# Query and key up-projections of one tile of tokens as a pair of 64-row matmuls, in a fused attention and feed-forward block

### What does this kernel compute?

```python
h = _layernorm(x, axis=-1) * (1 + ca) + sa
c_q = h @ W_dq                  # 256 -> 64
Q = (c_q @ W_uq).reshape(Bx, Sx, 16, 16)      # 64 -> 256
c_kv = h @ W_dkv
K = (c_kv @ W_uk).reshape(Bx, Sx, 16, 16)     # 64 -> 256
V = (c_kv @ W_uv).reshape(Bx, Sx, 16, 16)
scores = jnp.einsum('bqhd,bkhd->bhqk', Q, K) / 4
attn = softmax(where(causal, scores, -inf))
out = jnp.einsum('bhqk,bkhd->bqhd', attn, V).reshape(Bx, Sx, 256)
x = x + ga * (out @ W_o)
h = _layernorm(x, axis=-1) * (1 + cb) + sb
x = x + gb * (((h @ W1.T) + b1) @ W2.T + b2)
```

### What does the change do?

Query and key up-projection of the same tokens and heads become one issue of two matmuls. Each takes only the 64 partitions of its latents and weights, rows 0 to 63 and rows 64 to 127 of the array, and each writes its own bank. TensorE waits for both banks ahead of the first matmul, and nothing is issued at the key task's own place. The table puts the two tasks of a pair into the same slot: 20, 20, 22, 22 in place of 18, 19, 20, 22, and 26, 26, 28, 28 in place of 26, 27, 28, 29. The fills of the zero halves of `wuq` and `wuk` go away. What ScalarE and GpSimd do with the results stays.

```diff
@@ -92,11 +92,11 @@
     place("pre", (10, 11, 13, 14), LN1_T)
     place("pre", (15, 16), DOWN)
-    place("pre", (18, 19, 20, 22), UPS[0])
+    place("pre", (20, 20, 22, 22), UPS[0])
     ATTN_SLOTS = (12, 17, 23, 24)
     NORM_SLOTS = ((7, 8, 9, 10), (26, 27, 28, 29))
     place("post", ATTN_SLOTS, ATTN_OUT)
-    place("pre", (26, 27, 28, 29), UPS[1])
+    place("pre", (26, 26, 28, 28), UPS[1])
     place("post", (30, 31, 32, 34), LN2_T)
@@ -872,8 +872,6 @@
-            nc.vector.memset(wuq[DC:2 * DC, :], 0.0).then_inc(s["dve_const"], 1)
-            nc.vector.memset(wuk[0:DC, :], 0.0).then_inc(s["dve_const"], 1)
             nc.vector.memset(wuv[0:DC, :], 0.0).then_inc(s["dve_const"], 1)
@@ -1187,12 +1185,14 @@
-            pe.wait_ge(s["dve_const"], 3)
+            pe.wait_ge(s["dve_const"], 1)
             pe.wait_ge(s["loaded_w"], 16 * 9)
 
             def task_in(phase, b, task, batch):
 
                 name, i = task[0], task[-1]
+                if name == "up" and task[2] == 1:
+                    return
                 sc_ = scratch(phase, b, task)
@@ -1226,9 +1226,16 @@
                 elif name == "up":
-                    _, t, w, _ = task
-                    last = mm(sc_, (wuq, wuk)[w][:, t * P:(t + 1) * P], cqT[:, i * NQ:(i + 1) * NQ],
-                              start=True, stop=True)
+                    t = task[1]
+                    other = ("up", t, 1, i)
+                    if not on_side(phase):
+                        leave_ring(pe, ("task", b, other))
+                    elif phase.at[other] >= SIDE_BANKS:
+                        pe.wait_ge(*taken(phase, phase.tasks[phase.at[other] - SIDE_BANKS]))
+                    mm(sc_, wuq[0:DC, t * P:(t + 1) * P], cqT[0:DC, i * NQ:(i + 1) * NQ],
+                       start=True, stop=True).then_inc(s["scratch_ready"], 1)
+                    last = mm(scratch(phase, b, other), wuk[DC:2 * DC, t * P:(t + 1) * P],
+                              cqT[DC:2 * DC, i * NQ:(i + 1) * NQ], start=True, stop=True)
```

### Where does the old version spend its time?

One profiled execution on the slowest core, in us unless ns is written; L12 is line 12 of the kernel. 1 busy time (PEld: TensorE's weight loads), 2 busy tenths in 40 slices (PEclk: granted clock), 3 DMA queues, 4 the chain that ended last, 5 costly groups with the idle time before them and its releaser, 6 DMA issues.

```text
span 1393.3 us, 25005 instructions
## 1 busy us (share of the span) xinstructions
PE 1306.3 (94%) x8744; PEld 639.0 (46%) x8744; DVE 1016.9 (73%) x3176; ACT 821.0 (59%) x1226; POOL 322.5 (23%) x307
## 2 busy tenths in 40 slices
PE   5679989999999999999999999999999999999996
PEld 4124335443554445544454435544355444544455
DVE  3777767876877778777787767787778777878724
ACT  4127756667547576566666665475755667645660
POOL 1300520126001360016301251013600145010202
PEclk9679989999999999999999999999999999999999
DMA  4770386508662195614665077631866238550141
GB/s 107 171 122 32 86 154 132 120 2 152 148 150 71 51 165 126 141 40 99 141 150 103 29 135 165 130 93 41 158 142 123 59 77 146 122 117 32 18 125 43
DMA packets 100220, 146.80 MB, mean 105 GB/s; under 512 B 18051, under 2 KB 55619, under 8 KB 100095
## 3 DMA queue, kind: packets, MB, share of 16 engines
q1 hardware_dynamic: 100095, 145.20, 49.1%
HBM read 101.26 MB, written 34.62 MB: 98 GB/s over the span
## 4 chain that ended last, share of the span: by engine, by line
PE 70%; DVE 15%; ACT 5%; issue 4%; DMA 2%; SPq 2%; POOL 1%; ACTq 0%; DVEq 0%; POOLq 0%
PE u L1332 16%; PE sm L1299 15%; PE st L1316 13%; DVE sm L949 5%; PE sm L1230 4%; PE sm L1272 4%; PE sm L1251 4%; PE sm L1277 4%; PE st L1314 3%; DVE mx L953 3%; PE sm L1227 2%; PE sm L1223 2%; PE sm L1234 2%; ACT prob L847 1%; ACT xn L824 1%
## 5 line engine op out<-in xcount | busy, mean ns | idle before, releaser
L847 ACT ACTIVATE prob<-st 128x1024 f32<-128x1024 f32 (+3 forms) x768 | 584.8, 811 | 324.1 <-PE st L1316 321.0
L949 DVE CUSTOM_DVE_ANT_0 sm<-sm,mask_qk 128x128 f32<-128x128 f32 (+3 forms) x1024 | 480.7, 513 | 166.8 <-PE sm L1299 162.9
L1299 PE MATMUL sm<-ks,qs 96*128 96x512 bf16 (+3 forms) x1536 | 451.6, 337 | 27.4 <-DVE mx L949 10.4
L1316 PE MATMUL st<-qs,ks 99*128 99x512 bf16 (+3 forms) x1536 | 408.5, 329 | 1.8 <-ACT prob L847 1.1
L953 DVE TENSOR_REDUCE mx<-sm 128x1 f32<-128x512 f32 x512 | 333.2, 685 | 56.9 <-PE sm L1299 54.5
L1332 PE MATMUL u<-prob,vs 128*32 128x512 f32 (+3 forms) x3072 | 328.7, 501 | 8.7 <-ACT us L835 8.3
L1299 PEld LDWEIGHTS sm<-ks,qs 96*128 96x128 bf16 x1536 | 139.7, 98 | 296.1 <-issue 80.0
L1314 PE MATMUL st<-mask_kq,ident_b 128*128 128x128 bf16 x1024 | 205.7, 221 | 17.1 <-DMA qs<-mrow 12.1
L1316 PEld LDWEIGHTS st<-qs,ks 99*128 99x128 bf16 x1536 | 148.5, 99 | 120.9 <-ACT prob L847 20.2
L688 POOL TENSOR_TENSOR rstd<-var,half 128x8 f32<-128x8 f32 x15 | 24.6, 1642 | 591.7 <-DVE var L934 591.7
L949 DVE DVE_READ_ACCUMULATOR2_ANT mx<- 128x1 f32 x1024 | 142.6, 139 | 0.0
(11 more groups left out here) (139 smaller groups left out, 998.7 us busy)
## 6 DMA issues: line engine op xcount, KB each, us to landing
qs<-parts_scratch SPq DMA_DIRECT2D x186, 128.0 KB, 4.7
ks<-parts_scratch SPq DMA_DIRECT2D x186, 128.0 KB, 7.3
parts_scratch<-parts SPq DMA_DIRECT2D x30, 768.0 KB, 5.9
w<-L_ffn_W_dram SPq DMA_DIRECT2D x16, 1024.0 KB, 5.4
uc<-us SPq DMA_DIRECT2D x124, 64.0 KB, 2.4
xa<-L_attn_x_dram SPq DMA_DIRECT2D x7, 1024.0 KB, 5.7
w<-L_attn_x_dram SPq DMA_DIRECT2D x7, 1024.0 KB, 6.2
w<-inv_scratch SPq DMA_DIRECT2D x14, 512.0 KB
```

The costliest lines, as they stand in the source:

```text
L847: nc.scalar.activation(prob[:, n % 2, 2 * pair:2 * pair + 2, q0:NQ], st[:, pair, :, q0:NQ], ACT.Exp, scale=SCALE).then_inc(s["exped"], 1)
L949: last = nc.vector.tensor_tensor_reduce(out=scores, in0=scores, in1=mask_qk[:, NQ - w:NQ], scale=1.0, scalar=LOWEST, op0=ALU.add, op1=ALU. ...
L1299: last = mm(bank[:, j * w:(j + 1) * w], qs[0:ROWS, h, qb * P:(qb + 1) * P], ks[0:ROWS, h, k0:k0 + w], start=True, stop=True)
L1316: last = mm(st[:, pair, j, q0:NQ], ks[:, h, kb * P:(kb + 1) * P], qs[:, h, qh * NQ + q0:(qh + 1) * NQ], start=not diagonal, stop=True, ski ...
```

### How long did it take before?

| | |
|---|---|
| time, median of 3 runs | 1399.06 us (1388.55 to 1400.47) |
| profiled execution, its own time | 1394.97 us |
| span in the profile | 1393.3 us |
| TensorE matmul busy | 1306.3 us, 94% |
| VectorE busy | 1016.9 us, 73% |
| ScalarE busy | 821.0 us, 59% |
| GpSimd busy | 322.5 us, 23% |
| chain that ended last, by engine | PE 70%, DVE 15%, ACT 5%, issue 4% |
| of it, the up-projections (L1230) | 4% |

### Faster or slower?

The kernel now needs 2.2% more time.

The changed kernel takes 1427.87 us (median; 1422.06 to 1430.2) against 1396.86 us (1388.55 to 1400.47) for the kernel before in the same comparison: 1.0224 times as long, 95% interval 1.0167 to 1.0281. It is 31 us slower where 12 us less were forecast.

What follows compares the result with a forecast made beforehand. The prediction took TensorE to bound the kernel, with 70% of the chain of waits. 20 us saved by the pairs less 8 us given back made 12 us, from 1399 to 1387 us, between 1374 and 1402.

Steps and rivals of the forecast that it cites:

- The gain: Up-projections on TensorE: a pair costs 1.10 us instead of 1.72, saving 0.62 in each of 32 pairs, 20 us.
- The loss: Behind a pair, ScalarE empties two banks of a ring of three in turn: 0.3 us lost in 28 pairs, 8 us.
- The share of the maxima: The pair's slot gets a larger share of the maxima for a shrunken TensorE time; no size of its own.
- The two float32 passes of both products: In a pair on TensorE: if the first product's passes must end before the second starts, it saves 0.43 us, 14 in all.
- way to the slower side: Whole extra ScalarE emptying waited for, 28 times 1.1 = 31 us, array gives 14: about 1416 us; slower by over 1%: 0.12.
- a gain of 14 us: Array's saving over 32 pairs if float32 passes limit the sharing, 0.43 us a pair; used in the 1416 us case.
- the removed fills: Fills of the zero halves of the weights, short and at the start; no size given.

### Why was the prediction wrong?

**The gain: the products were read as being on the path, and in a pair they are not.** The prediction took 0.62 us off for each of 32 pairs, 20 us, because the chain of waits went through the up-projections of the kernel before. The pair did become as short as forecast: 1.10 us on the chain, where one product took 0.86 before. But the max tiles (score tiles for VectorE's row maxima) that follow a pair wait for ScalarE, which empties the two banks one after the other, four readings of 0.5 to 0.6 us. The key's product has the whole emptying of the query's bank as slack, whether it is shared or not. With the pair put back on 128 rows, one product after the other, a batch whose granted clock stayed at 1.00 (2.4 GHz, "full clock" below) took 165.8 us against 166.0 with the sharing, and in both it is 3.28 us from the start of a pair to its second bank being empty. TensorE's wait for ScalarE ahead of the max tiles was 1.2 us in such a batch without the sharing and 4.0 us with it, so that about what the array saved in its four pairs, four times 0.62 us, was waited for. The 20 us were worth nothing. The Trainium skill states in "TensorEngine Tiling (Array Packing)", section "PSUM Bottleneck", that tiling speeds up the products and not the emptying of their banks. The traces agree, with these 3.28 us.

**The loss: far too small, and the larger part of it at another wait.** The prediction gave 0.3 us back for each of 28 pairs, 8 us in all, because ScalarE empties two banks of a ring of three one after the other behind a pair. A batch at full clock lost 3.4 us, 162.6 to 166.0. That is a net loss of 0.85 us for each of its four pairs, with nothing gained, at that rate 24 us for 28 pairs. The runs split it: the tasks in twos in their slots, each still with its own wait and on 128 rows, cost 1.3 us a batch; issuing the two together behind the wait for both banks another 1.9; the sharing the last 0.2. Of the 1.9 us, 1.7 are a wait ahead of the pair, and for VectorE, which has to read a max tile out of the second bank: TensorE stood there for 2.4 us a batch with the joint wait, and for 0.7 us without. The prediction had no term for it.

**The share of the maxima was named and got no term of its own.** The table that spreads the max tiles gives a slot more of them for each task in it, so the slots of the pairs got one tile more each. The rest is spread anew as well: slots 12 to 17, which hold no pair, took 22.6 us instead of 21.8, and 21.8 again with the old share. With it put back and all else as changed, the kernel took 1.0116 times the time before, against 1.0224 for the change: about half of the loss. A batch at full clock took 164.4 us. That is not a further part of the split above, as the tasks in twos have the new share in their 1.3 us.

**The clock was not in the sum at all.** Work had gone from TensorE and waits had come, so it stood idle for longer around the pairs: 3.6 us of slots 18 to 24 instead of 0.5, and 4.7 us of slots 25 to 30 instead of 2.4, both at full clock. In four of the five middle batches (1 to 5 of eight, counted from 0) the granted clock then fell to 1.2 GHz for a stretch, in three of them in slots 25 to 30, in one in slots 18 to 24, and the batch took 2.5 to 4.2 us more than the undisturbed 166.0. The kernel before has such stretches as well, for 1.3 us a batch in the mean, so that the net is 1.3 us a batch (168.6 - 166.0 against 163.9 - 162.6). That the clock fell for want of work around the pairs, and not for the half-height form, is shown from both sides: 64-row products without pairs took 1.0020 times the time before, with one low stretch in batches 1 to 6 where the kernel before had four, and the changed kernel with every key product computed twice, half-height products and pairs and all, had none in these batches and took 1.0162 instead of 1.0224.

**What held.** The two float32 passes of both products do run side by side. The prediction's way to the slower side, 1416 us, had the direction and is still 12 us short of the measured 1428. Its sum is not what happened: it left the array a gain of 14 us, which came to nothing, and knew neither the wait ahead of the pair nor the clock. No run took the removed fills alone.

The main cause, then: a pair takes two of the ring's three banks at once. TensorE waits for both ahead of it, the second one to be read by VectorE, and behind it ScalarE empties both in turn, with one more max tile in the slot. That lost 3.4 us in each batch at full clock, which the shorter product could not give back as it was off the path. The idle TensorE lost the rest to the lower clock: of some 23 us that the five middle batches lost, 17 are the first (5 times 3.4) and 6 the second.

Not settled is how the 1.3 us of the tasks in twos divide between the moved maxima and ScalarE's emptying. The run that freed a bank after its first reading brought slots 18 to 24 from 28.3 to 27.1 us, but made ScalarE slower, and ended at 1.0232. Nor is it known why some batches keep the clock and others, with the same instructions, don't. The sum of the idle time does not tell: in slots 25 to 30 the kernel before stood idle for 2.4 us and its clock fell in four of five middle batches, and with the key's product twice it was 3.1 us and the clock never fell. In the kernel before 1.6 us of it lay in slot 28 alone, and the clock fell in that slot or just behind it; with the key's product twice no slot of the stretch held more than 1.2 us.

### What carries over to other kernels?

Before two products are put side by side, follow what takes them out of their banks: if one engine empties them in turn, the second product was already hidden behind the first emptying, and its speed is worth nothing. A pair also takes its banks together: look up which engine has to read the second bank free ahead of it, as that wait was the largest single part of the loss here, 1.7 of 3.4 us a batch. Count what is left of the ring while both banks stand full, and look at every table that deals out work by the tasks of a slot. Where an engine at the limit of the kernel is made faster and then waits, read its granted clock batch by batch: part of a loss may be the clock's.

### What did the runs show of the hardware?

More work made the changed kernel faster: 64 matmul instructions more over the whole kernel, in time in which TensorE would have waited, took slots 25 to 30 from as much as 26.1 us to 21.88 in each of the batches 1 to 6, at a granted clock of 1.00 throughout this stretch.

Two float32 products on separate halves of the rows run side by side though each is two instructions: both first passes start at 473.60, both second ones at 474.13 and 474.14, and the pair holds the chain for 1.10 us where one product on all rows holds it for 0.86.

Products on 64 rows that run alone were not free: with the up-projections of the kernel before on half the rows, and nothing beside them, a batch at full clock took 163.7 us instead of 162.6.
